# The tail of a fused attention and FFN block: the inner layernorm's first pass in a buffer of its own, and transposes one slot later from the FFN on

### What does this kernel compute?

```python
x = x + layernorm(attn(layernorm(x), qkv_w, proj_w, proj_b))
x = x + layernorm(ffn(layernorm(x), weight, gamma, beta, ln_weight, ln_bias))

def attn(x, qkv_w, proj_w, proj_b):      # D = 2048, 32 heads, head width 64
    qkv = x @ qkv_w.T                    # windowed: key j for query i if i-8 <= j < i+8
    a = softmax(where(m != 0, (q @ k.T) * scale * m, -inf))
    return (a @ v) @ proj_w.T + proj_b

def ffn(x, weight, gamma, beta, ln_weight, ln_bias):
    xn = (x - mean(x)) * rsqrt(var(x) + EPS) * ln_weight + ln_bias
    return (xn @ sign(weight).T) * max(abs(weight)) * gamma + beta
```

### What was edited?

The first pass of the inner layernorm writes `ymid` instead of `at` (but for tile 0), so it doesn't wait for the spill; the spill is waited for where the projection's copy out of PSUM overwrites the tile's `at` buffer, in the same slot as the layernorm but behind it. `ymid` lies where the FFN weight's staging was, so tile 1 waits for the last strip. From slot 6 on the squares go to a throwaway buffer `junk` instead of the bf16 buffers. Slot 6 has no transposes; slots 7 to 10 have those of tiles 4 to 7, after the first group of the slot instead of the third.

```diff
+    ymid = place("ymid", D, F32, at_f)
+    junk = place("junk", D, BF16, at_wp + 57344)
...
+    def turned(s):
+        j = s - 2 if s < FFN0 else s - 3
+        return j if job(j) and s != FFN0 else None
...
 # PE
-                    j = s_ - 2
-                    if ng == 2 and job(j):
+                    j = turned(s_)
+                    if ng == (2 if s_ < FFN0 else 0) and j is not None:
                         t.wait_ge(xn_made, j + 1)
...
 # ACT
+            def squares(s_, j):
+                return xb(j) if s_ < FFN0 else junk[:]
...
-                    if j >= 2:
+                    if s_ < FFN0 and j >= 2:
                         s.wait_ge(half_tr, 2 * (j - 2) + 2)
-                    s.activation(xb(j), at(j), AF.Square, accum_out=sc(j, 4)).then_inc(a_sq, 1)
+                    elif s_ == FFN0:
+                        s.wait_ge(bank_mm, 4 * NT)
+                    elif s_ > FFN0:
+                        s.wait_ge(y_sq, j)
+                    s.activation(squares(s_, j), at(j), AF.Square, accum_out=sc(j, 4)).then_inc(a_sq, 1)
...
-                if job(s_ - 2):
-                    s.wait_ge(half_tr, 2 * (s_ - 2) + 2)
-                    dst, src = halfT(s_ - 2, 1)
+                if turned(s_) is not None:
+                    s.wait_ge(half_tr, 2 * turned(s_) + 2)
+                    dst, src = halfT(turned(s_), 1)
                     s.copy(dst, src).then_inc(tev_s, 1)
...
 # DVE
                 def take(ng):
                     if s_ < FFN0:
+                        if ng == 0 and job(c):
+                            v.wait_ge(y_out, 16 * (c + 1))
                         evac(s_ - 1 + LEAD, ng)
...
                 if job(c):
-                    v.wait_ge(y_out, 16 * (c + 1))
                     v.wait_ge(y_sq, c + 1)
-                    then(v.scalar_tensor_tensor(at(c), at(c), sc(c, 11), lnw[:], ALU.subtract, ALU.mult))
+                    if c == 0:
+                        mid = at(c)
+                        v.wait_ge(y_out, 16)
+                    else:
+                        mid = ymid[:]
+                        if c == 1:
+                            v.wait_ge(signed, 32)
+                            v.wait_ge(amaxed, 32)
+                    then(v.scalar_tensor_tensor(mid, at(c), sc(c, 11), lnw[:], ALU.subtract, ALU.mult))
                     v.wait_ge(y_rstd, c + 1)
                     if c >= 2:
                         v.wait_ge(half_tr, 2 * (c - 2) + 2)
-                    v.scalar_tensor_tensor(xb(c), at(c), sc(c, 12), lnb[:], ALU.mult, ALU.add).then_inc(xn_made, 1)
+                    v.scalar_tensor_tensor(xb(c), mid, sc(c, 12), lnb[:], ALU.mult, ALU.add).then_inc(xn_made, 1)
...
-                if job(c):
-                    v.wait_ge(half_tr, 2 * c + 1)
-                    dst, src = halfT(c, 0)
+                if turned(s_) is not None:
+                    v.wait_ge(half_tr, 2 * turned(s_) + 1)
+                    dst, src = halfT(turned(s_), 0)
                     v.tensor_copy(dst, src).then_inc(tev_v, 1)
```

More of the change, by code:

```diff
@@ L739, in _ @@
                         s.wait_ge(a_sq, j + 1)
-                    elif j - NT < 2:
-                        s.wait_ge(half_tr, 2 * (j - 2) + 2)
-                    else:
-                        s.wait_ge(f_sq, u - 1)
-                    s.activation(xb(j), ft(u), AF.Square, accum_out=sc(u, 14)).then_inc(f_sq, 1)
+                    elif j == NT:
+                        s.wait_ge(y_sq, NT)
+                    else:
+                        s.wait_ge(f_sq, u)
+                    s.activation(junk[:], ft(u), AF.Square, accum_out=sc(u, 14)).then_inc(f_sq, 1)
                 if job(j):
@@ L754, in _ @@
                         s.wait_ge(last_made, ng + 1)
-                        s.activation(block(xb(NT), ng), block(ft(NT - 1), ng), AF.Square,
+                        s.activation(block(junk, ng), block(ft(NT - 1), ng), AF.Square,
                                      accum_out=fin[:, 4 + ng:5 + ng]).then_inc(last_sq, 1)
@@ L772, in _ @@
                         s.wait_ge(f_sq, u + 1)
-                    s.activation(xb(j), at(j), AF.Square, accum_out=sc(j, 10)).then_inc(y_sq, 1)
+                    s.activation(squares(s_, j), at(j), AF.Square, accum_out=sc(j, 10)).then_inc(y_sq, 1)
                     rstd(sc(j, 12), sc(j, 12), j + 1, y_var, eps2, 1.0 + EPS).then_inc(y_rstd, 1)
```

### Where does the old version spend its time?

How to read it: one execution, slowest core, us unless ns; L and a number is a source line. 1 busy time by engine, 2 the same in 40 slices (tenths; PEclk the granted TensorE clock), 3 DMA queues, 4 the chain that set the end, 5 groups by cost and what they waited for, 6 DMA issues and landing times.

```text
span 728.4 us, 13295 instructions; the slowest of 8 cores (720.7 to 728.4 us)
## 1 busy us (share of the span) xinstructions
PE 659.3 (91%) x4048; PEld 356.1 (49%) x4048; DVE 425.7 (58%) x798; ACT 331.3 (45%) x888; POOL 205.5 (28%) x271
## 2 busy tenths in 40 slices
PE   0599999999999999999999999999989958689993
PEld 0354444445666666666666665444434424334441
DVE  7894110112667777777777776324776648777655
ACT  0222000001577777777777778402433404544244
POOL 2000010000666666666666667200001000000000
PEclk9999999999999999999999999999999989989997
DMA  8995949930447767667667765953434393744453
GB/s 187 278 233 142 177 71 154 169 53 1 59 62 118 125 119 122 121 117 123 117 117 119 120 112 91 162 154 61 143 115 139 104 334 117 231 146 144 145 199 118
DMA packets 18101, 98.66 MB, mean 135 GB/s; under 512 B 2274, under 2 KB 2274, under 8 KB 11490
## 3 DMA queue, kind: packets, MB, share of 16 engines
q0 software_dynamic: 10656, 67.11, 44.2%
q1 hardware_dynamic: 7378, 30.71, 17.2%
HBM read 114.59 MB, written 16.78 MB: 180 GB/s over the span
## 4 chain that ended last, share of the span: by engine, by line
PE 67%; DVE 11%; issue 10%; DMA 6%; ACT 3%; POOL 1%; DVEq 1%; ACTq 0%; POOLq 0%
PE bank L528 30%; PE bank L504 15%; PE bank L591 13%; DMA y_scratch<-abuf 6%; DVE bnst L784 3%; DVE abuf L921 3%; PE bank L544 2%; PE bank L552 2%; PE bank L553 2%; PE bank L565 2%; DVE abuf L961 1%; ACT tstrip L718 1%; ACT xnb L773 1%; DVE KTz L829 0%; DVE pstrip L830 0%
## 5 line engine op out<-in xcount | busy, mean ns | idle before, releaser
L528 PE MATMUL bank<-lnT,wbf 128*128 128x512 bf16 (+2 forms) x1280 | 248.4, 338 | 0.0
L528 PEld LDWEIGHTS bank<-lnT,wbf 128*128 128x128 bf16 x1280 | 122.8, 98 | 83.8 <-issue 0.4
L417 POOL TENSOR_TENSOR tstrip<-tstrip,maskb 128x288 f32<-128x288 f32 x128 | 93.5, 731 | 158.4 <-DVE tstrip L807 158.4
L504 PE MATMUL bank<-vwbf,lnT 128*128 128x512 bf16 (+1 forms) x576 | 128.8, 382 | 5.2 <-ACT lnT L660 5.2
L718 ACT ACTIVATE tstrip<-tstrip,soft 128x144 f32<-128x144 f32 x256 | 103.6, 405 | 44.4 <-DVE soft L866 44.0
L591 PE MATMUL bank<-Wp,attnT 128*128 128x512 bf16 x512 | 115.0, 383 | 0.5 <-DVE attnT L861 0.5
L591 PE MATMUL bank<-Wf,attnT 128*128 128x512 fp8e4 x512 | 113.7, 384 | 0.0
L807 DVE TENSOR_TENSOR tstrip<-bank,maskm 128x288 f32<-128x288 f32 x128 | 58.1, 454 | 64.1 <-PE bank L544 63.9
L504 PEld LDWEIGHTS bank<-vwbf,lnT 128*128 128x128 bf16 (+1 forms) x576 | 54.8, 97 | 75.4 <-issue 12.4
L591 PEld LDWEIGHTS bank<-Wf,attnT 128*128 128x128 bf16 x512 | 50.6, 99 | 61.2 <-issue 3.1
L591 PEld LDWEIGHTS bank<-Wp,attnT 128*128 128x128 bf16 x512 | 50.1, 99 | 59.3 <-issue 3.2
(11 more groups left out here) (95 smaller groups left out, 696.3 us busy)
## 6 DMA issues: line engine op xcount, KB each, us to landing
fwstage<-ffn_wt SPq DMA_DIRECT2D x32, 512.0 KB, 6.6
wbf<-qk_strips POOLq DMA_DIRECT2D x32, 512.0 KB, 6.3
xbuf<-x_shard POOLq DMA_DIRECT2D x8, 1024.0 KB, 14.8
Wp<-proj_wt POOLq DMA_DIRECT2D x4, 2048.0 KB, 33.7
xre<-x_shard POOLq DMA_DIRECT2D x8, 1024.0 KB, 8.7
y_scratch<-abuf POOLq DMA_DIRECT2D x8, 1024.0 KB, 6.3
ybuf<-y_scratch SPq DMA_DIRECT2D x8, 1024.0 KB, 6.8
out<-fbuf POOLq DMA_DIRECT2D x7, 1024.0 KB, 8.6
```

Of the source, the lines that this page charges most:

```text
L417: g_.tensor_add(ts(g)[:, i * QUERIES:(i + 1) * QUERIES], ts(g)[:, i * QUERIES:(i + 1) * QUERIES], maskb[:, b * QUERIES:(b + 1) * QUERIES]) ...
L504: last = t.matmul(vbanks[n % 4][0:rows, :], lnT[:, kc * TOK + 128 * vt:kc * TOK + 128 * vt + rows], vwbf[:, (ng % 2) * FULLW + kc * NB:(ng ...
L528: last = t.matmul(qkbanks[gg % 3][:, 0:wd], wslot(2 * ph + is_k)[:, kc * 128:(kc + 1) * 128], lnT[:, kc * TOK + c0:kc * TOK + c0 + wd], st ...
```

### How fast was the old version?

| | before |
|---|---|
| time, median of 3 | 728.91 us (727.24 to 729.54) |
| profiled execution's own time | 729.89 us |
| its span on the slowest core | 728.4 us (the other cores 720.7 and up) |
| PE busy | 659.3 us, 91% |
| DVE busy | 425.7 us, 58% |
| ACT busy | 331.3 us, 45% |
| chain that ended last, PE | 67% |
| chain, spill DMA `y_scratch<-abuf` | 6% |

### What was expected?

In the tail PE has the longest work but waits 25.5 us for DVE's normalized tiles. Saving 25.5 + 2.5 - 5 = 23 us from 728.9 gives 706 us, range 700 to 713.

### Did it help?

Run time went down by 2.2%.

| | before | after |
|---|---|---|
| time, median | 729.22 us (727.24 to 729.58) | 712.44 us (712.33 to 712.82) |
| ratio | | 0.9777 (95% interval 0.9758 to 0.9797) |
| span, slowest core | 728.4 us | 710.7 us (others 707.4 and up) |
| PE busy | 659.3 us, 91% | 657.1 us, 92% |
| DVE busy | 425.7 us | 425.3 us |

What follows compares the result with a forecast made beforehand.

Steps and rivals of the forecast that it cites:

- the 23 forecast: Whole kernel: 25.5 us of PE waits plus 2.5 of half-clock starts, less 5 for a late tile 7, saved.
- The rival: Slots 6 to 8: earlier spills, loads and squares collide, DVE's slots grow, PE meets full banks; about 732 us; slower: chance 0.02.
- All waits of the projection slots go: Projection slots: PE's waits for normalized tiles made late by the spill vanish, about 6 us.
- Slot 6's 8.4 us: First FFN slot: of DVE's 10.89 us spill wait PE lost 8.4 us, which the change removes.
- 11 us of remaining waits: PE's waits from DVE's own pace, 20.55 us a slot against 15; later transposes' slack removes most of them.
- some 5 us in slot 10: Slot 10: late beta, DVE's two long slots and 5 us of layernorm bring tile 7 some 5 us late for PE.
- The late beta: Slot 6: scaling gamma and beta becomes a wait, as beta took 13.1 us to land from the projection's end.
- half-clock starts: PE's slow starts after idle stretches in the tail vanish, 2 to 3 us in all, an estimate.

### Why the time fell by 16.8 us, and less than the 23 forecast

The prediction was 706 us in a range of 700 to 713; 712.44 was measured, 0.6 us from the upper end. The direction and the cause held, the saving was put too large by 6 us. The rival, that DVE's slots would grow and PE meet full banks instead, didn't come: DVE's slots 7 and 8 kept their 20.54 us, and PE waited only before transposes.

**The main cause, shown.** The time fell because the inner layernorm's first pass no longer waits until its tile's spill to DRAM has landed. With that wait put back and all else of the change kept, the kernel took 727.61 us, 0.3% under the kernel before; with it off and the transposes where they had been, 715.45 us, 1.9% under. The squares' throwaway buffer was in both kernels, so it isn't what made the difference. The spill had been on the path in two ways. In the projection slots it made each normalized tile late, and without it the stretch from slot 2's transposes to the first FFN matmul took 48.47 us instead of 55.45. In slot 6 DVE stood 10.89 us for it, and without it slot 7's first pass began 23.3 us after the first FFN matmul instead of 32.0. The spill of that slot took 13.3 us from issue to landing, while other loads ran, against 6.3 us for the one a slot earlier.

**Part of the gain is the spread between the cores.** The metric is the slowest core. Before, slot 6's first pass began between 9.9 and 13.9 us after the first FFN matmul, depending on the core, and the cores' spans were 720.7 to 728.4 us; after, it began at 0.9 us on all 8, and the spans were 707.4 to 710.7. The median core gained 15.2 us, the slowest 17.7. The prediction reasoned from the slowest core alone.

**All waits of the projection slots go, about 6 us: right.** None is left in slots 3 to 5 and 0.36 us in slot 2, and the stretch shrank by 7.0 us, slow starts behind the waits included.

**Slot 6's 8.4 us go: right at that place, but that isn't the gain.** PE has no wait in slots 6 and 7 now. What reaches the end is how much earlier DVE begins its long slots: 32.0 - 23.3 = 8.7 us, since slots 7 and 8 take DVE 20.5 us each before and after. Another 1.8 us come behind them: from DVE's first pass of slot 9 to PE's last matmul it is 63.2 us instead of 65.0, since fewer groups follow the last transposes. These and the projection's 7.0 make 17.5 of the 17.7 us that the slowest core's span lost. With the spill wait back and the transposes still later, PE's first wait was cut to 2.29 us, but 8.83 us, for DVE's copy, came a slot later, so PE's slack was worth little there.

**The later transposes would give PE slack of a slot and more, so that of 11 us of remaining waits only some 5 us in slot 10 stay: this step failed.** Left were 9.4 us. The forecast had the normalized tile as the only thing that the transposes wait for. They also need their PSUM space free, that is DVE's and ACT's copies of the previous transposed tile, and DVE makes its copy only in the middle of its slot, ending 11.8 us in. So the change, which let PE run a slot ahead, met a wait that had never come last before: 6.9 us for DVE's copy and 2.1 for ACT's, in slots 8 to 10, in place of 5 us in slot 10. The Trainium skill, page "PSUM — Partial Sum Buffer", section "Engine vs sequencer instructions", calls VectorE's and ScalarE's queues strict FIFO (DVE is VectorE, ACT ScalarE); the trace agrees, PE waited 3.12 us although the transposed half had been in PSUM since 588.9 and DVE copied it at 605.02.

**But the copy's place is only the smaller part of it.** With both copies moved to the start of the slot the waits for them vanished, and the normalized tile was late instead, by 2.29 and 5.35 us: the second is the wait of about 5 us that had been forecast. The kernel took 709.72 us, 2.7 less. The forecast had left out that, with DVE's slots at 20.5 us and PE's at 14.7, tile 6 is late as well as tile 7.

**The late beta: right, and now shown.** The forecast said that the load of beta would become a wait with DVE's long slots behind it. DVE waited 3.94 us for gamma and 2.41 for beta. With beta waited for only where it is added, the kernel took 710.29 us, and the stretch from the first FFN matmul to PE's last shrank by 2.37 us, so nothing in slots 7 to 9 absorbs a delay of DVE.

**2 to 3 us of half-clock starts would go: somewhat too large.** The sum had 2.5. PE's busy time for the same matmuls fell by 2.2 us, and the span by 1.6 us beyond the waits (17.7 - 16.1), with everything else in that. Slow starts go only where the waits go: in the changed kernel the 64 matmuls after each of the two 3.1 us waits took 15.62 and 15.56 us against 13.98 at full clock.

Together: 25.5 us of waits less 9.4, and 1.6 besides, make 17.7; the forecast was 25.5 less 5, and 2.5 besides, 23. So 4.4 of the 5.3 us too much are waits that stayed.

**The small share of the later transposes, shown as a size, argued as a mechanism.** Alone they gave 0.28%; on top of the spill's removal they gave the step from 715.45 to 712.44 us. In the changed kernel 15 groups of matmuls, 3.46 us each, stand behind the last transposes instead of 17, which is 6.9 us; but the last transposes themselves start 4.6 us later, counted from the first FFN matmul (73.8 against 69.2), because they wait for DVE anyway. With the transposes back, the last matmuls also followed a 4.01 us wait and took 59.74 us instead of the 58.87 of the kernel before. That balance, 6.9 + 0.9 - 4.6 = 3.2 us, fits the 3.1 us between the two FFN stretches (130.59 and 127.52 us), but it was read from the two traces and not varied by itself.

### What carries over to other kernels?

When a pass waits for a store only because it overwrites the stored tile, give it another buffer and wait where the tile is really overwritten; read the size of the gain from how much earlier the engine that paces the following stage starts, not from the bottleneck engine's wait at that place (the two were close here, 8.7 and 8.4 us). When work is moved so that an engine can run ahead, list everything that the moved instructions wait for, the release of their output buffer too: the wait that never came last is the next one. A load's semaphore on an engine that sets the pace belongs at the load's first use.

### What did the runs show of the hardware that was not expected?

A wait of PE can cost more than its length. The mean granted clock, as a share of 2.4 GHz, was 0.72 from 605.85 to 612 us of the changed kernel and 0.70 from 626.3 to 632, so part of each stretch ran at the lower level of 1.2 GHz, each time right after PE had stood for 3.1 us (and 0.69 between the two halves); it was 1.00 from 646.1 to the end. The Trainium skill, page "TensorE: Matmul & The Clock Gate", section "What's actually happening", says that an idle PE falls to 1.2 GHz and comes back after activity; these rows agree.

The length of the last wait alone doesn't tell whether it happens. The next 64 matmuls took 13.98 us after waits of 1.49, 2.29 and 2.52 us, but 15.6 after 3.12, and 14.9, with the 16 transposes at 1.80 instead of 1.05, after 2.89. Yet in the kernel before, the 272 matmuls behind a wait of 3.20 us took 58.87 us, 0.216 us each, as at full clock, while with the spill wait back the 240 behind waits of 2.30 and 0.69 us took 53.56 instead of 51.96.

Whether it reaches the end depends on what follows. In slots 8 and 9 of the changed kernel PE has to wait for DVE at the next transposes anyway, and the slow start is hidden in that. Behind the last wait nothing hides it: with DVE's and ACT's copies moved to the start of the slot, the last 240 recorded matmuls took 53.97 us after a wait of 5.35, and 51.96 in the changed kernel, where the last two waits were 0.62 and 0.69. So 2 us of what moving the copies had gained were given back.
